# Reordering the change-over from the graph part to the expert part: twelve early tiles, later pair tiles, tables in small pieces

**Profiler page.** One profiled execution on the slowest core, in us unless ns is written; L12 is line 12 of the kernel. 1 busy time (PEld: TensorE's weight loads), 2 busy tenths in 40 slices (PEclk: granted clock), 3 DMA queues, 4 the chain that ended last, 5 costly groups with the idle time before them and its releaser, 6 DMA issues. The chain is left out here.

```text
span 1305.3 us, 24120 instructions
## 1 busy us (share of the span) xinstructions
PE 1215.6 (93%) x7816; PEld 707.5 (54%) x7816; DVE 799.1 (61%) x2238; ACT 510.3 (39%) x902; POOL 502.0 (38%) x536
## 2 busy tenths in 40 slices
PE   7879999999999999999999997895999999699995
PEld 4334445445445445445444544563777777477773
DVE  4646677677677678667767766675444444244442
ACT  3425345335435434534533532332333333233331
POOL 1001423432441441442342243572455446454454
PEclk9989999999999999999999999997999999799998
DMA  7113434533532532533443223595888879688886
GB/s 258 54 37 105 159 101 131 183 108 102 191 117 82 195 131 78 181 143 107 140 179 106 74 99 132 183 198 132 164 169 177 174 164 205 137 179 173 171 165 81
DMA packets 119795, 184.91 MB, mean 142 GB/s; under 512 B 42400, under 2 KB 46496, under 8 KB 119712
## 3 DMA queue, kind: packets, MB, share of 16 engines
q1 hardware_dynamic: 88032, 108.14, 27.0%
q0 software_dynamic: 31680, 75.65, 26.1%
HBM read 82.95 MB, written 92.41 MB: 134 GB/s over the span
## 5 line engine op out<-in xcount | busy, mean ns | idle before, releaser
L572 POOL DMA_INDIRECT sorted_x<-X2S,slot x128 | 124.9, 976 | 256.3 <-DVE X2S L881 207.0
L1352 PE MATMUL ACC<-XN,W1H 128*128 128x256 f16 (+1 forms) x1440 | 195.1, 253 | 2.8 <-DVE XN L958 2.8
L1352 PE MATMUL ACC<-VV,PR 128*128 128x512 f16 x768 | 176.6, 381 | 0.4
L1352 PE MATMUL ACC<-XN,W1L 128*128 128x256 f16 (+1 forms) x720 | 166.3, 252 | 0.0
L1352 PE MATMUL ACC<-XTH,WM 128*128 128x512 f16 x512 | 156.2, 382 | 3.9 <-DVE WM L952 3.9
L614 POOL DMA_INDIRECT out_dram<-XTH,token x72 | 112.2, 1559 | 121.4 <-DVE XTH L1285 108.3
L1352 PE MATMUL ACC<-WV,XTH 128*128 128x512 f16 x512 | 152.3, 379 | 0.0
L1352 PE MATMUL ACC<-TT,XTH 128*128 128x512 f16 x512 | 152.3, 379 | 0.0
L614 POOL DMA_INDIRECT out_dram<-XTL,token x68 | 105.8, 1556 | 99.0 <-DVE XTL L1285 76.7
L1352 PEld LDWEIGHTS ACC<-XN,W1H 128*128 x1440 | 129.9, 99 | 14.1 <-issue 3.2
L705 ACT ACTIVATE TT<-ACC 128x512 f16<-128x512 f32 x64 | 38.2, 597 | 227.9 <-PE ACC L1352 227.9
(11 more groups left out here) (231 smaller groups left out, 2129.3 us busy)
## 6 DMA issues: line engine op xcount, KB each, us to landing
XBUF<-sorted_x SPq DMA_DIRECT2D x50, 528.0 KB, 4.3
XBUF<-in_x_dram SPq DMA_DIRECT2D x16, 1024.0 KB, 5.5
ADJ<-in_adj_dram SPq DMA_DIRECT2D x16, 1024.0 KB, 5.3
out_dram<-XBUF SPq DMA_DIRECT2D x16, 1024.0 KB, 5.0
XBUF<-sorted_x SPq DMA_DIRECT2D x40, 264.0 KB, 4.0
wraw<-in_L_ffn_W_dram SPq DMA_DIRECT2D x16, 512.0 KB, 6.3
sorted_x<-X2S,slot POOLq DMA_INDIRECT x128, 3.6
out_dram<-XTH,token POOLq DMA_INDIRECT x72, 5.9
```

The lines of the kernel that those rows point to most:

```text
L572: pool.indirect_dma_start(out=sorted_x[c], out_offset=bass.IndirectOffsetOnAxis(ap=slot[:, par, j, c:c + 1], axis=0), in_=X2S[:, par, j, : ...
L1352: last = pe.matmul(bank, left(a, k), right(c, k), start=(k == 0 and n == 0), stop=(k == whole - 1 and n == 2))
```

**Timings so far.**

- median of 3 runs: 1306.35 us (1306.08 to 1308.22)
- profiled execution, its own time: 1307.38 us
- its span in the trace: 1305.3 us
- TensorE (PE) busy: 1215.6 us, 93%
- VectorE (DVE) busy: 799.1 us, 61%
- ScalarE (ACT) busy: 510.3 us, 39%
- GpSimd (POOL) busy: 502.0 us, 38%

**Computes.**

```python
def gnn(feature, graph, weight, wq, wk):
    output = einsum('bni,io->bno', feature, weight)
    q, k = feature @ wq, feature @ wk
    alpha = einsum('bno,bmo->bnm', q, k)
    alpha = maximum(alpha, 0.0) * (graph != 0)
    alpha = softmax(alpha, axis=1)
    return einsum('bnm,bmo->bno', alpha, output)

def ffn(x, Wg, W1, W2):                   # W1: 8 x 512 x 256, W2: 8 x 256 x 512
    logits = xf @ Wg                      # xf: 8192 x 512
    topk_scores, topk_idx = top_k(logits, 2)
    probs = softmax(topk_scores)
    combine[token, expert] += probs
    h = relu(einsum('td,edc->etc', xf, W1))
    y = einsum('etc,ecd->etd', h, W2)
    return einsum('te,etd->td', combine, y)

x = x + gnn(layernorm(x), adj, weight, wq, wk)
x = x + ffn(layernorm(x), Wg, W1, W2)
```

**Change tried.**

`EARLY` becomes 12, so that twelve tiles are planned from the counts of the first 14 graphs. The pair tiles of a half lie at 14, 16, 18 ... 32 (before: 11, 13, 16, 18 ... 33); the pads stay behind the additions of tiles 4 to 7. Three tiles instead of two are loaded before the last graph's rows are stored, into the two buffers that are free by then (`place_of`). GpSimd scatters two of the four row blocks of the graph before the last, then normalises the rows of the last graph, and then scatters the other two. On TensorE, ScalarE and VectorE the order of the steps of the first tiles and of the last graph's routing is another; the results of tiles 0 to 2 go to the same pair of banks (`bank`), so that only tile 3 needs the banks in which logits and positions stand. GpSimd adds a tile's first 128 rows as soon as they are there, without waiting for the second 128. The tables of the other tiles are computed in pieces, one per tile from tile 4 to tile 20, where before they were built whole or in long pieces from tile 3 to tile 11. `factors` is moved up unchanged but for the buffer number. ScalarE's order (left out below) follows that of VectorE.

```diff
@@ -64,7 +64,7 @@
     SUB = ROWS // P
     GROUPS = 2 * E
     REGION = T + P
-    EARLY = 8
+    EARLY = 12
     RING = 4
     META = 16
     WIDE = D + META
@@ -74,9 +74,9 @@
     TILES = FULL + HALVES
     NT = 2 * TILES
     assert JT == 4 and KT == 4 and CT == 2 and E == 8 and B % 2 == 0
-    assert (T - 2 * N - (E - 1) * (ROWS - 1)) // ROWS >= EARLY == 2 * RING
-
-    HALVED = [EARLY + 3 + 2 * h + h // 2 for h in range(HALVES)]
+    assert (T - 2 * N - (E - 1) * (ROWS - 1)) // ROWS >= EARLY == 3 * RING
+
+    HALVED = [EARLY + 2 + 2 * h for h in range(HALVES)]
     assert HALVED[-1] < TILES - 1 and HALVES % 2 == 0 and HU % 5 == 0
 
     def halved(n):
@@ -87,8 +87,17 @@
         before = sum(h < t for h in HALVED)
         return c * HU + SUB * before if halved(n) else c * FULL + t - before
 
+    def place_of(n):
+        return n % 2 if n < 4 else (n - 2) % RING
+
+    def before_in(n):
+        return n - 2 if n in (2, 3) else n - RING if n >= 6 else None
+
     def loaded(n):
-        return sum(16 * SUB if halved(m) else 16 for m in range(n % RING, n + 1, RING))
+        return sum(16 * SUB if halved(m) else 16 for m in range(n + 1) if place_of(m) == place_of(n))
+
+    def bank(n):
+        return 0 if n < 3 else n % 2
 
     ENTRIES = max(FULL, HU)
 
...
@@ -461,8 +470,9 @@
                     sp.wait_ge(table_steps, N_EARLY)
                     for h in range(2):
                         sp.wait_ge(rows_scattered[h], 2 * JT * 16 * (B // 2 - 1))
-                    load_tile(0, free=False)
-                    load_tile(1, free=False)
+                    load_tile(0)
+                    load_tile(1)
+                    load_tile(2)
                 sp.wait_ge(x1_ready, 4 * (b + 1))
                 settle(sp)
                 sp.dma_start(out_v[b], X[:, par, :].rearrange("p (j d) -> p j d", j=JT)).then_inc(x1_stored, 16)
@@ -476,10 +486,11 @@
                 graph(i, 1)
             graph(B // 2 - 1, 0, last=True)
             graph(B // 2 - 1, 1, last=True)
+            load_tile(3)
             sp.wait_ge(x2_ready, 4 * B)
             sp.wait_ge(x1_stored, 16 * B)
-            for n in range(2, EARLY):
-                load_tile(n, free=n >= RING)
+            for n in range(4, EARLY):
+                load_tile(n)
             for par in range(2):
                 sp.wait_ge(rows_scattered[par], 2 * JT * 16 * (B // 2))
             for c in range(2):
...
 
                 pool.wait_ge(slot_ready, 2 * (r + 1))
                 settle(pool)
                 pool.wait_ge(gate_steps, 6 * (r + 1))
                 settle(pool)
-                for j in range(JT):
+                for j in tiles:
                     for c in range(2):
                         pool.indirect_dma_start(
                             out=sorted_x[c], out_offset=bass.IndirectOffsetOnAxis(ap=slot[:, par, j, c:c + 1], axis=0),
@@ -582,7 +593,12 @@
                     rows(r, 1 - par, i - 1 + par)
                 if not (last and par == 1):
                     layernorm_scale(b + 1, 0)
-                if not static or b > 0:
+                if last and par == 1:
+                    scatter(r, 1 - par, (0, 1))
+                    layernorm_scale(b, 1)
+                    rows(b, par, B // 2 - 1)
+                    scatter(r, 1 - par, (2, 3))
+                elif not static or b > 0:
                     scatter(r, 1 - par)
 
             graph(0, 0)
@@ -595,9 +611,6 @@
             graph(B // 2 - 1, 0, last=True)
             graph(B // 2 - 1, 1, last=True)
 
-            layernorm_scale(B - 1, 1)
-            rows(B - 1, 1, B // 2 - 1)
-
             def pad(c, e):
 
                 g = c * E + e
...
                 add_rows(n, n % RING)
-                if n == EARLY // 2:
+                if n == RING:
                     pool.wait_ge(table_steps, N_COUNTS)
                     pool.wait_ge(pad_tokens, 3)
-                if n == TILES + EARLY // 2:
+                if n == TILES + RING:
                     pool.wait_ge(pad_tokens, 6)
                 c, t = divmod(n, TILES)
-                if EARLY // 2 <= t < EARLY:
-                    for e in range(2 * t - EARLY, 2 * t - EARLY + 2):
+                if RING <= t < RING + E // 2:
+                    for e in range(2 * (t - RING), 2 * (t - RING) + 2):
                         pad(c, e)
             for q in range(RING):
                 pool.wait_ge(y_added[q], 16 * SUB * len(range(q, NT, RING)))
...
@@ -1229,11 +1272,15 @@
                         xt_low(b + 1, 1 - par, [2, 3])
                     if j == 2 and not front:
                         rows_low(0, 0)
+                        factors(0)
                     dve.wait_ge(attention_psum, 4 * b + j + 1)
                     dve.scalar_tensor_tensor(out=Xt(par, j), in0=ACC[j][:, :], scalar=g_res[:, 0:1], in1=Xt(par, j),
                                              op0=ALU.mult, op1=ALU.add).then_inc(x1_ready, 1)
                     if j == 1 and routed:
                         place(b - 1, 1 - par, i - 1 + par)
+                if not front:
+                    factors(1)
+                    rows_low(1, 1)
                 statistics(b, par, 1)
 
             graph(0, 0)
...
                 dve.wait_ge(row_factors, 2 * (n + 1))
                 dve.wait_ge(y_psum, 2 * n + 2)
-                dve.tensor_scalar(YF[q][:, 1, :], YB[par][1][:, :], fr[:, q, 1:2], None,
+                dve.tensor_scalar(YF[q][:, 1, :], YB[bank(n)][1][:, :], fr[:, q, 1:2], None,
                                   ALU.mult).then_inc(y_second, 1)
 
 
-            rows_low(1, 1)
             hidden(0, 0)
             hidden(1, 1)
+            rows_low(2, 0)
+            result(0)
             x2_low(B - 1, 0)
             x2_low(B - 1, 1)
-            factors(0)
-            result(0, 0, 0)
+            factors(2)
+            result(1)
             x2_low(B - 1, 2)
             x2_low(B - 1, 3)
-            factors(1)
-            rows_low(2, 0)
+            hidden(2, 0)
+            rows_low(3, 1)
+            factors(3)
             route(B - 1)
-            rows_low(3, 1)
-            factors(2)
-            factors(3)
-            hidden(2, 0)
+            result(2)
+            hidden(3, 1)
+            rows_low(4, 0)
             place(B - 1, 1, B // 2 - 1)
-            rows_low(4, 0)
-            result(1, 1, 1)
-            hidden(3, 1)
-            counts_of_groups()
-            table_full(0)
-            result(2, 2, 0)
             pad_tokens_of(0)
 
             for n in range(4, NT):
                 if n < NT - 1:
                     rows_low(n + 1, 1 - n % 2)
                 hidden(n, n % 2)
-                result(n - 1, (n - 1) % RING, 1 - n % 2)
+                result(n - 1)
                 factors(n)
                 if n == 4:
+                    counts_of_groups()
+                if n == 5:
+                    table_full_groups(0)
+                if n == 6:
+                    table_full_rows(0)
+                if n == 7:
                     factors_full(0)
-                if n == 5:
+                    table_half_counts(0)
+                if n == 8:
                     table_half_starts(0)
-                if n == 6:
-                    table_half(0)
-                if n == 7:
+                if n == 9:
+                    table_half_groups(0)
+                if n == 10:
+                    table_half_rows(0)
+                if n == 11:
+                    table_half_experts(0)
+                if n == 12:
                     factors_half(0)
-                if n == 8:
-                    table_full(1)
-                if n == 9:
+                if n == 13:
+                    table_full_groups(1)
+                if n == 14:
+                    table_full_rows(1)
+                if n == 15:
                     factors_full(1)
+                    table_half_counts(1)
+                if n == 16:
                     table_half_starts(1)
-                if n == 10:
-                    table_half(1)
-                if n == 11:
+                if n == 17:
+                    table_half_groups(1)
+                if n == 18:
+                    table_half_rows(1)
+                if n == 19:
+                    table_half_experts(1)
+                if n == 20:
                     factors_half(1)
                 if n == TILES + RING - 1:
                     pad_tokens_of(1)
-            result(NT - 1, (NT - 1) % RING, (NT - 1) % 2)
+            result(NT - 1)
 
 
         @block.tensor
...
@@ -1542,13 +1592,14 @@
             def out_half(n, s, experts):
                 par = n % 2
                 W = (W2H, W2L)
+                earlier_y = n - 1 if n > 2 else n
                 w = experts[s % len(experts)] * (CT * D)
                 if s == 0:
                     pe.wait_ge(hidden_high, n + 1)
                     pe.wait_ge(hidden_low, n + 1)
-                if n > 1:
-                    pe.wait_ge((y_first, y_second)[s], n - 1)
```

(119 more changed lines are left out.)

**Predicted.** TensorE was taken to set the end, busy in the expert part except at three places. Savings 22.6 + 4.6 + 2.6 + 9 − 4 = 35 us gave 1271 us, range 1262 to 1285.

**Outcome.** Run time went down by 3.1%.

The changed kernel takes 1266.71 us (median of 4 runs, 1265.01 to 1267.07) where the kernel before took 1306.74 us beside it: 40.0 us less, ratio 0.969 with a 95% interval of 0.9673 to 0.9706. The profiled execution has a span of 1264.7 us, against 1305.3 us.

A forecast was written before the change was run, and what follows sets the result against it.

The forecast's parts named there:

- the main cause: First pair tile of each half, moved from 11 to 14 with pads kept, no longer waits for its load; 22.6 us together.
- the slow work behind the waits: TensorE's low clock in 895–905 and 1130–1135, after the pair-tile waits, was to go: about 4.6 us.
- the tables: Long table run on VectorE falls into pieces, removing TensorE's idle time in 905–915: 2.6 us.
- the change-over: Transition 800–840: normalised rows before half the scatters and three early tiles filling the gap bring 9 of 14 us.
- what is taken back: GpSimd's nearly gapless chain up to 888 holds TensorE through the ring of four result buffers: 4 us subtracted.
- the three tiles: Moving the first pair tile gives three tiles of about 6.8 us TensorE work, some 20 us, against 11.3 us waits.
- Both waits for pair tiles: TensorE's waits for the first pair tile's load in each half, 11.3 us each, both expected to go.
- way to end slower: Last graph's routing delayed, GpSimd's run ends 10 us later, waits return with a late pair table: about 1312 us; slower 0.04.

**Why the prediction came true, and which of its steps missed.**

The prediction was 1271 us in a range of 1262 to 1285 us; measured were 1266.71 us, so 40.0 us were gained and 35 were forecast. The direction and the main cause were right; the other terms of the sum had another size than forecast, and one was missing. That the sum came within 5 us is in part luck: the slow work behind the waits was counted 1.5 us too small and the tables about as much too large, and of the change-over both what it gives and what is taken back were counted some 2 us too small.

**The main cause.** TensorE had stood still for 11.3 us in each half of the expert part, because the load of the first pair tile (number 11 of the half) waits for eight scatters of pad rows, the zero rows at the ends of the experts' regions. GpSimd issues these two by two between additions to the output; in the first half the last left only at 883.90 us, and SyncE, whose queue issues the load, waited 24.3 us for the pads. The prediction's step was that the first pair tile, moved to 14 with the pads where they were, would find its pads ready and both waits would go. This move with twelve early tiles, and nothing else of the change, took the kernel from 1306.65 to 1277.97 us: 28.7 us, over two thirds of the 40.0 us. In its trace no wait for a load was left. The prediction counted the three tiles at about 6.8 us each; they take 6.1 us, so they give 18 us and not 20, still more than 11.3 us.

**Both waits for pair tiles were forecast to go, and one did not go wholly.** The prediction weighed the pads against the three tiles, and there it was right. But the same load also needs the table of pair tiles, and the change builds that table in small pieces, the last of them at tile 11; a late pair table stood in the prediction only as part of its way to end slower. In the changed kernel the table is complete at 887.97 us, nine microseconds after the last pad was issued; the load goes out at 888.88 us, and TensorE waits 4.6 us for it and works slowly afterwards (granted clock 0.50 in 895–900), 7.3 us between tiles 12 and 13 in all. With the tables built in long pieces, nearly as before, and the rest of the change kept, this wait was gone.

**The slow work behind the waits was forecast at 4.6 us; it measured 6.1 us.** TensorE gained 14.3 and 14.4 us across the two places, 28.7 us in all, of which 22.6 us were waiting. In the kernel before the granted clock was 0.50 in 1125–1130 and 0.52 in 1130–1135, the lower of the two levels (1.2 of 2.4 GHz), after TensorE had done nothing in 1120–1125; in the changed kernel it is 1.00 through 1080–1120, where the same tiles now run without a stop. The Trainium skill ("TensorE: Matmul & The Clock Gate", section "HAM oscillation — how this bites in real kernels") tells of a kernel in which waits for a DMA let the clock fall, so that the work behind each wait runs slowly; these traces agree, with 2.9 and 3.1 us behind waits of 11.3 us each. The forecast took the stretches 895–905 and 1130–1135; it left out 890–895 and 1125–1130, where TensorE did its first 1.27 and 1.25 us of work at a clock of 0.50, which is most of the difference.

**The small pieces of the tables were counted as a gain of 2.6 us; they brought none that can be told.** The long pieces had cost 3.3 us at tile 8 and 4.9 us around tile 12, more than the prediction saw, and in the changed kernel these stops are gone. The late table of pair tiles took 7.3 us back, which leaves 0.9 us. With the long pieces put back into the changed kernel it took 1268.09 us (1265.79 to 1270.13) against 1266.71 us (1265.01 to 1267.07).

**The change-over from the graphs to the experts was forecast to bring 9 us and to give 4 us back through the ring of results.** Tile 4 came 10.8 us sooner. The wait of 5.9 us for the last graph's normalised rows is gone: they are ready before half the scatters, and early tiles fill the time. And the ring did take back its part: TensorE ran ahead of GpSimd, whose scatters, additions and pads follow each other with gaps of 0.3 us, VectorE waited 6.3 us for an addition to end, and tile 7 lost 6.1 us. So the mechanism was right and both sizes were too small, by amounts that nearly cancel: 10.8 − 6.1 = 4.7 us against the forecast 9 − 4 = 5 us. A kernel with the new change-over and the addition by halves, but eight early tiles, pair tiles from 11 and long tables, took 1293.51 us, 13.1 us less than before. In its trace the lead of 11.9 us at tile 4 had shrunk to 5.4 us at tile 10, about what the last pad had gained (878.66 against 883.90 us); it was lost to the long table pieces on VectorE as well as to the ring.

**The step that was missing is the addition by halves,** which the prediction named nowhere in its sum. GpSimd now adds a tile's first 128 rows to the output without waiting for the second 128. This alone took the kernel from 1305.84 to 1299.98 us. It removed stops that made every few tiles about 0.5 to 0.66 us longer, each behind a load of an expert number into a register; the even spacing of the pair tiles alone did not (1308.18 us). From tile 13 to 44 and from 45 to 69 this kernel gains 1.7 and 3.1 us, in the same places where the changed kernel gains 1.4 and 3.1 us. So these stops are most of the 5 us by which the prediction fell short.

By the starts of the tiles the changed kernel's 40.6 us of span are 28.7 us at the two pair waits, 5.4 us up to tile 7, 0.9 us by the tables, 4.5 us in the small steps and 1.1 us at the end. The gains of separate kernels do not simply add up: 28.7 us from the pair tiles and 13.1 us from the change-over with the addition by halves are 41.8 us, where the kernel that has both, with long tables, gained 38.6 us (1268.09 against 1306.65 us). The second of them had already gained 2.0 and 2.1 us at the two pair waits, which cannot be gained again where these waits are gone.

**What to carry to other kernels.**

When a tile has to wait for something that is built up meanwhile, put the tiles that need nothing of it first, and list everything that its load waits for: here the pads had their time and the table, cut into small pieces, then came last. An engine that gets ahead of a slower chain may not keep its lead: with eight early tiles, 5.4 us were left of 11.9 us, where the chain's last step had gained 5.2 us. So look at what that last step gains and not at the lead. A large gain can hide small ones of another kind: the times at which each tile starts, side by side for two traces, show them.

**What was not expected of the hardware.**

A load of one number into a register by TensorE's queue took 0.30 us in most tiles of the kernel before (63 of 84 after 850 us) and up to 1.10 us in some. All ten stops of TensorE after 850 us that the profile puts down to no wait follow a load of 0.89 us or more, begun 0.29 to 0.48 us after GpSimd's second addition of a tile; they lasted 0.18 to 0.46 us. Other loads that began there were short: one at 0.35 us took 0.32 us. With the additions issued by halves, most of the slow loads began 0.54 us or more after the second addition and took up to 0.96 us (after 900 us), but no stop was left. Why the load is slow there, and why 0.89 us stops TensorE in one order of additions and 0.96 us does not in the other, stays open.

The Trainium skill ("DMA: Bandwidth & Descriptors", section "Latency and other measured facts") gives about 600 ns as the floor of a `tensor_load`. The loads here, TENSOR_LOAD in the trace and of a number in SBUF, took 0.30 us in most tiles, and the measurement decides.
